# Reordering the graph stage and carrying two normalizations into the tropical stage

**Profiler page.** The page is one execution under the profiler, slowest core; times in us unless marked ns, Lnnn a source line. Parts: engine busy times, 40 slices in busy tenths (PEclk is TensorE's granted clock), DMA queues, the critical chain, the costliest instruction groups (busy, mean ns, idle before and its releaser), DMA issues. The chain is left out here.

```text
span 1989.2 us, 22228 instructions; the slowest of 8 cores (1971.8 to 1989.2 us)
## 1 busy us (share of the span) xinstructions
PE 1796.7 (90%) x6710; PEld 672.8 (34%) x6710; DVE 1871.2 (94%) x2771; ACT 1771.6 (89%) x1990; POOL 1550.1 (78%) x1174
## 2 busy tenths in 40 slices
PE   5789599999999999999999999999999998789999
PEld 4667422222222222222222222222222222244456
DVE  5787499999999999999999999999999999599998
ACT  3555399999999999999999999999999994499995
POOL 4566299999999989999999999999999999411111
PEclk9978689999999999999999999999999997699999
DMA  7265378988888889999995567556556756244646
GB/s 152 70 187 164 109 174 193 196 184 186 188 186 179 183 189 209 217 237 214 212 220 149 144 171 170 145 146 168 148 150 170 184 146 158 70 101 90 146 85 138
DMA packets 216648, 324.68 MB, mean 163 GB/s; under 512 B 41536, under 2 KB 89280, under 8 KB 216384
## 3 DMA queue, kind: packets, MB, share of 16 engines
q1 hardware_dynamic: 210128, 305.43, 63.7%
q0 software_dynamic: 6400, 17.83, 4.8%
HBM read 275.74 MB, written 37.49 MB: 157 GB/s over the span
## 5 line engine op out<-in xcount | busy, mean ns | idle before, releaser
L1506 DVE SCALAR_TENSOR_TENSOR t_vchain<-row,cut,t_vchain 128x512 f32<-128x512 f32 x2159 | 1436.4, 750 | 7.7 <-PE t_vchain L1435 2.6
L1486 ACT ACTIVATE t_achain<-t_achain 128x1024 f32<-128x1024 f32 x1530 | 1404.1, 1117 | 2.8 <-PE t_achain L1435 2.7
L1435 PE MATMUL t_achain<-xop,awt 128*128 128x512 bf16 x3072 | 933.6, 386 | 91.3 <-ACT t_achain L1486 4.1
L1418 POOL TENSOR_TENSOR t_gbest<-t_gbest,t_grow 128x1536 f32<-128x1536 f32 x255 | 876.4, 3437 | 42.5 <-DMA t_grow<-dxg_scratch 13.7
L1435 PE MATMUL t_vchain<-xop,vwt 128*128 128x512 bf16 x2176 | 746.8, 386 | 6.9 <-DVE t_vchain L1506 4.2
L1423 POOL TENSOR_SCALAR t_gbest<-t_gbest,wt 128x512 f32<-128x512 f32 x765 | 514.1, 687 | 26.0
L1435 PEld LDWEIGHTS t_achain<-xop,awt 128*128 128x128 bf16 x3072 | 177.6, 97 | 758.3 <-ACT t_achain L1486 725.2
L1435 PEld LDWEIGHTS t_vchain<-xop,vwt 128*128 128x128 bf16 x2176 | 213.2, 98 | 307.7 <-DVE t_vchain L1506 74.2
L1669 POOL DMA_DIRECT2D f_cl<-f_gate x15 | 12.9, 858 | 169.1 <-DVE f_gate L1923 169.1
L1853 ACT ACTIVATE f_piece<-f_t,coef 128x1024 f32<-128x1024 f32 x96 | 115.1, 1235 | 0.0
L1718 PE MATMUL f_chain<-f_t,diag 128*128 128x512 f32 x192 | 93.2, 609 | 16.5 <-ACT f_chain L1859 14.0
(11 more groups left out here) (132 smaller groups left out, 1022.5 us busy)
## 6 DMA issues: line engine op xcount, KB each, us to landing
row<-dxv_scratch SPq DMA_DIRECT2D x640, 256.0 KB, 5.9
t_grow<-dxg_scratch SPq DMA_DIRECT2D x255, 256.0 KB, 6.2
dxv_scratch<-n_dx SPq DMA_DIRECT2D x8, 1024.0 KB, 9.3
f_t<-t_scratch SPq DMA_DIRECT2D x16, 512.0 KB, 4.6
dxv_scratch<-dxv_scratch SPq DMA_DIRECT2D x15, 512.0 KB, 9.7
f_cvx<-f_ccv POOLq DMA_DIRECT2D x15, 512.0 KB, 6.7
f_cl<-f_gate POOLq DMA_DIRECT2D x15, 512.0 KB, 4.6
t_scratch<-t_vout SPq DMA_DIRECT2D x17, 256.0 KB, 6.3
```

Of the source, the lines that this page charges most:

```text
L1418: pool.tensor_tensor(gbest[:], old, differences, ALU.add).then_inc(g_moved, 1)
L1435: mm = pe.matmul(chain[:, lo:hi], weights, xop[:, u * HALF // UNIT, begin + lo:begin + hi], start=first, stop=True, skip_group_check=True)
L1486: act.activation(chain, chain, ACT.Relu).then_inc(a_relued, 1)
L1506: dve.scalar_tensor_tensor(chain, x, cut, chain, ALU.max, ALU.max).then_inc(v_maxed, 1)
```

**Timings so far.**

| what | value |
|---|---|
| median of the runs | 1993.77 us (1992.71 to 1994.83) |
| profiled execution | 1991.01 us |
| its span (core 2, slowest of 1971.8 to 1989.2) | 1989.2 us |
| VectorE busy | 1871.2 us, 94% |
| TensorE busy | 1796.7 us, 90% |
| ScalarE busy | 1771.6 us, 89% |
| GpSimd busy | 1550.1 us, 78% |

**Task.**

```python
# x: (64, 256, 256), adj: (64, 256, 256); per core T = 2048 tokens of D = 256, F = 1024
def gnn(x, adj, eps, W1, b1, rms_w, W2, b2):
    agg = eps * x + einsum('bnm,bmd->bnd', adj, x)
    h = agg @ W1 + b1
    h = silu(h * rsqrt(mean(h**2) + 1e-6) * rms_w)
    return h @ W2 + b2

def ffn(x, Wt, bt, ...):
    t = max(x[:, None, :] + Wt[None], axis=-1) + bt      # tropical product, T x 1024 maxima over 256
    trop = s * max(t*sl_cvx + of_cvx) + (1 - s) * min(t*sl_ccv + of_ccv)
    g = sigmoid(x @ Wg + bg)
    return (g * trop + (1 - g) * gelu(x @ Wc + bc)) @ Wd + bd

x = x + gnn(layernorm(x), adj, ...)      # x1
x = x + ffn(layernorm(x), ...)
```

**Patch.** The normalization helpers move into a class `Norm` that both stages use; it has a PSUM bank of its own in the graph stage (before, it shared `ps_a` with the aggregation) and takes the fourth v chain's bank, unused in the first three v runs, in the tropical stage. Within the graph stage GpSimd's half of the multiply by `rs` goes to VectorE, its fills of `xop` and its diagonals go to ScalarE, the statistics of x are taken a step earlier, and the parts of the normalization sit at other places of each engine's program. Steps 6 and 7 (NT - 2 and NT - 1) are finished in the tropical stage.

```diff
@@ stage_gnn, SyncE
                 first_rows(0, ROWS_EARLY // 2)
                 s.load_first_grow(sp)
                 store(NI - 2, 0)
-                store_norm(NI - 2)
                 first_rows(ROWS_EARLY // 2, ROWS_EARLY)
                 store(NI - 1, 1)
-                store_norm(NI - 1)
@@ stage_gnn, GpSimd
                 def step(i, hh, par):
+                    add_bias(i, hh, par)
                     for f in range(1, FT):
...
-                        if f == 3 and late(i):
-                            differences(i - 3)
+                        if f == 5 and late(i):
+                            norm.differences(pool, i - 3)
...
-                    pool.memset(s.xop[SEL:P, i], 1.0).then_inc(const_set, 1)
...
-                        diagonal(i - 1)
...
-                    values = h[:, par, FT // 2:]
-                    pool.tensor_tensor(values, values, rs[:].unsqueeze(1).to_broadcast([P, FT // 2, W]), ALU.mult)\
-                        .then_inc(v_pool_done, 1)
...
-                for j in range(NI - 3, NI):
-                    differences(j)
-                diagonal(NI - 1)
+                norm.differences(pool, NI - 3)
@@ stage_gnn, TensorE
-                        if f == 4 and late(i):
-                            turn_norm(i - 3, 0)
+                        if f == 6 and late(i):
+                            norm.turn(pe, i - 3, 0)
...
-                    if late(i):
-                        turn_norm(i - 3, 1)
                     if not is0(i):
                         project(i - 1, 1 - par, 0, range(FT - 2))
                     squares(i)
                     if not is0(i):
                         project(i - 1, 1 - par, 0, range(FT - 2, FT))
+                    if late(i):
+                        norm.turn(pe, i - 3, 1)
                     if not last:
-                        if late(i):
-                            pe.wait_ge(rest_done, i - 2)
                         aggregate(i + 1, 1 - par)
...
-                for j in (NI - 2, NI - 1):
-                    for k in range(2):
-                        turn_norm(j, k)
@@ stage_gnn, ScalarE
+                        if f == 2 and late(i - 1):
+                            norm.middle(act, i - 4)
+                        if f == FT - 1 and late(i):
+                            norm.turned_x(act, i - 3)
...
-                    if not last:
-                        x_root(i + 1)
+                    if is0(i):
+                        x_root(1)
...
                     act.activation(root[:], var[:], ACT.Sqrt).then_inc(root_done, 1)
                     if late(i):
-                        middle(i - 3)
+                        norm.turned_dx(act, i - 3)
+                    if i < NI - 2:
+                        x_root(i + 2)
                     if not last:
                         aggregates(i + 1)
+                    act.activation(s.xop[SEL:P, i], ones[SEL:P, 0:1].to_broadcast([P - SEL, s.T]), ACT.Identity)\
+                        .then_inc(const_set, 1)
+                    if not is0(i):
+                        diagonal(i - 1)
                     for f in range(FT):
                         silu(i, par, f)
...
-                norm_root(NI - 2)
-                turned_dx(NI - 3)
-                middle(NI - 3)
-                for j in (NI - 2, NI - 1):
-                    turned_x(j)
-                    turned_dx(j)
-                    if j == NI - 2:
-                        norm_root(NI - 1)
-                    middle(j)
+                norm.norm_root(act, NI - 2)
+                norm.turned_dx(act, NI - 3)
+                norm.middle(act, NI - 3)
+                diagonal(NI - 1)
@@ stage_gnn, VectorE
                     if not last:
                         normalise(i + 1, hh + par, 1 - par)
...
+                    if not early(i):
+                        for k in range(1, FINISH):
+                            finish(i - 2, hh - 1, par, k)
...
+                    if i < NI - 2:
+                        for k in range(TT + 2):
+                            x_stats(i + 2, hh + 1, par, k)
...
                     newton_rsqrt(dve, (tmp[:, 0], tmp[:, 1]), rs[:], var[:], root[:], rs_done, at + 1)
                     dve.wait_ge(sq_done, (i + 1) * FT)
-                    values = h[:, par, 0:FT // 2]
-                    dve.tensor_tensor(values, values, rs[:].unsqueeze(1).to_broadcast([P, FT // 2, W]), ALU.mult)\
-                        .then_inc(v_done, 1)
-                    if late(i):
-                        lowest(i - 3)
-                    if not early(i) and not last:
-                        norm_rs(i - 2)
+                    for k in range(2):
+                        values = h[:, par, k * (FT // 2):(k + 1) * (FT // 2)]
+                        dve.tensor_tensor(values, values, rs[:].unsqueeze(1).to_broadcast([P, FT // 2, W]), ALU.mult)\
+                            .then_inc(v_done, 1)
...
-                for k in range(FINISH):
-                    finish(NI - 1, NI // 2 - 1, 1, k)
-                remainder(NI - 2)
-                norm_rs(NI - 1)
-                lowest(NI - 2)
-                for k in range(TT):
-                    norm_tile(NI - 1, 1, k)
-                remainder(NI - 1)
-                lowest(NI - 1)
+                finish(NI - 1, NI // 2 - 1, 1, 0)
@@ stage_tropical
+    TURNED_AT = (2, 4, 7, 10, 12, 15)
+    for n, rows in enumerate(TURNED_AT):
+        loads.append((v_ends[v_last(rows)], "turned", n))
-        vout = [sb(f"t_vout{g}", [P, VW]) for g in range(V_CHAINS)]
+        vout = [s.x1[:, k].rearrange("p t d -> p (t d)") for k in range(2)] + [s.ndx[:], s.nxT[:].rearrange("p c w -> p (c w)")]
+        norm.bank = vchain[V_CHAINS - 1][:]
@@ stage_tropical, SyncE
-                s.store_parts(sp, T // STEP - 1)
+                    elif what == "turned":
+                        (norm.store_turned, norm.store_differences, norm.store_parts)[n % 3](sp, NT - 2 + n // 3)
@@ stage_tropical, GpSimd
+                norm.differences(pool, NT - 2)
                 for d in range(D):
+                    if d == 3:
+                        norm.differences(pool, NT - 1)
@@ stage_tropical, TensorE
+                norm.turn(pe, NT - 2, 0)
+                turns = {4: (NT - 2, 1), 14: (NT - 1, 0), 20: (NT - 1, 1)}
                 for side, p, bank in pe_order:
+                    if side == "a" and bank == 0 and p in turns:
+                        norm.turn(pe, *turns[p])
@@ stage_tropical, ScalarE
+                norm.norm_root(act, NT - 1)
+                norm.turned_x(act, NT - 2)
                 act.activation(s.warm[:], s.eps[:], ACT.Gelu).then_inc(warm_done, 1)
...
+                                if p == 3:
+                                    norm.turned_dx(act, NT - 2)
+                                elif p == 6:
+                                    norm.middle(act, NT - 2)
+                                elif p == 13:
+                                    norm.turned_x(act, NT - 1)
+                                elif p == 19:
+                                    norm.turned_dx(act, NT - 1)
+                                elif p == 22:
+                                    norm.middle(act, NT - 1)
@@ stage_tropical, VectorE
+                for k in range(norm.FINISH - 1):
+                    norm.stats(dve, NT - 1, 1, k)
                 for p, (r, q, g) in enumerate(v_passes):
+                    if p == 4:
+                        norm.norm_rs(dve, NT - 1)
+                    elif p == 11:
+                        norm.remainder(dve, NT - 2)
+                    elif p == 16:
+                        norm.lowest(dve, NT - 2)
+                        for t in range(norm.TT):
+                            norm.norm_tile(dve, NT - 1, 1, t)
+                    elif p == 33:
+                        norm.remainder(dve, NT - 1)
+                    elif p == 39:
+                        norm.lowest(dve, NT - 1)
```

More of the change, by code:

```diff
@@ L294, in newton_rsqrt, with __init__, sb, sem @@
     return at + 5
+class Norm:
+    STATS = 2 * (STEP // P) + 1
+    FINISH = STEP // P + 3
+    def __init__(self, s, ctx):
+        def sb(name, shape, dt=F32):
+            return ctx.enter_context(s.nc.sbuf_tensor(name, shape, dt))
+        def sem(name):
+            return ctx.enter_context(s.nc.semaphore(name))
+        self.s, self.D, self.TT = s, s.D, STEP // P
+        D, TT = self.D, self.TT
+        self.stat, self.aggr = sb("g_stat", [P, TT, 6]), sb("g_aggr", [P, TT, 2])
+        self.nvar, self.nroot, self.nrs = sb("n_var", [P, TT]), sb("n_root", [P, TT]), sb("n_rs", [P, TT])
+        self.ntmp = sb("n_tmp", [P, 2, TT])
+        self.nxn = sb("n_xn", [P, TT, D + 1])
+        self.rest = self.nxn[:, :, 0:D]
+        self.x1_done, self.stat_done = sem("g_x1_s"), sem("g_stat_s")
+        self.nroot_done, self.nrs_done = sem("n_root_s"), sem("n_rs_s")
+        self.nxn_done, self.ndx_done, self.turned = sem("n_xn_s"), sem("n_dx_s"), sem("n_turned")
```

(126 more changed lines are left out.)

150 lines of the change are left out of this document (48 added, 102 removed).

**Predicted.** It took a serial hand-over alone to bound the stage border: 12 to 13 us earlier there, about 8 us kept after carried work, plus 6 us in graph steps, makes 14 us. Forecast 1980 us, range 1968 to 1991.

**After the run.** The kernel needs nearly the same time, 0.28% more.

The changed kernel is slower by 0.28%: 1998.58 us, the median of 43 runs, against 1992.74 us of 42 runs of the kernel before beside them; the ratio is 1.0028, 95% interval 1.0017 to 1.0039. Its profiled execution took 1997.19 us, with a span of 1995.4 us on the slowest core. Some executions of either kernel are disturbed and some per cent longer; they are left out of the ratios.

The account below looks back on a forecast made before the run.

Parts of the forecast that it names:

- The graph steps: Graph stage: 0.7 to 1 us saved a step, 6 us in all, less ScalarE's fills and diagonals.
- the wait of 1.06 us: Late graph steps: TensorE, busy for most of each, waited 1.06 us for the normalised x.
- The prediction's other side: In-order queues hold TensorE and row loads, ScalarE's added work delays SiLU: 24 us lost against 8 saved, 2010 us; no own chance.
- The border: Between graph and tropical stages: serial hand-over shortened, first maxima at 238 to 239 us, 12 to 13 us earlier.
- The carried work: Tropical stage's first rows: remainders, roundings, tiles and root chain cost VectorE about 4.5 us, ScalarE about as much.
- the 2.84 us of the same rounding: Graph steps: rounding beside GpSimd's multiply took 2.84 us against 0.69 us alone, counted towards the steps' saving.

**Why the prediction was wrong.**

It forecast 1980 us, 14 us faster; measured was a ratio of 1.0028 (1.0017 to 1.0039), 5.6 us slower than 1992.7 us. The main cause is one hand-over in the graph stage. The new order has VectorE write the lowest part of the normalised x after its fourth bias addition of a step, and for that ScalarE must have rounded the middle part, which it does only after its third square; that square waits for GpSimd, and the first two are late behind the SiLU. So in step 6 VectorE stood 1.47 us and TensorE 2.05 us on the slowest core; over all cores VectorE stood 8.4 us in steps 4 to 7 together, and 0 us in the kernel before. With that rounding put one square earlier and nothing else changed, VectorE's wait fell to 2.9 us, and the last sum of x1 came at 224.5 us instead of 232.2 (means of the cores), 7.6 us earlier and more than the 5.3 us that the graph stage had lost. The mean span of all cores over the runs agrees: 1981.5 us against 1985.7 us of the changed kernel (standard errors 1.3 and 0.4 us). The ratio of that kernel, 1.0017 (0.9970 to 1.0063), is too wide to decide. Steps 4 to 7 are the ones with this hand-over; steps 1 to 3 got 8.3 us shorter.

**The graph steps, forecast 6 us faster, were 5.3 us slower: the step that failed.** The prediction saw what would leave VectorE and the wait of 1.06 us that would go, and summed those as if each operation could be set at its new place for nothing. It did not follow where the moved operations now stood in each engine's queue and which wait would end last there. This step is 11 of the 19 us between forecast and measurement. With the old order and only two normalizations carried over, the last x1 sum was at 226.6 us, as before (226.9), so this loss belongs to the new order. The prediction's other side named late SiLUs through ScalarE's fills and diagonals, at 3 us a step; with those left in place and the rounding moved, the loss was gone, so they were a part of the lateness at most. Even then the graph steps were 2.4 us faster and not 6: where two bias additions had followed each other after 1.0 us, a rounding and a tile now stand between them.

**The border, forecast 12 to 13 us shorter, was 9.3 us shorter (22.8 to 13.5 us, from the last x1 sum to the first v maximum).** The mechanism was right: the block ends when SyncE has issued its last loads. The mis-sized term was that issuing. The prediction left SyncE's second four row loads at what they took before, 2.6 us in the mean of the cores. In the changed kernel, where the stores of step 6 no longer stand between them and the first four, they took 4.9 us (6.94 us on the slowest core); with the new graph order and those stores put back they took 2.7 us. That is 2.3 of the 3 us that are missing. With the four issued in the tropical stage the stretch was 8.3 us, and the chains lost nothing.

**The carried work, forecast at 4.5 us of VectorE, cost 9.4 us.** The prediction priced each operation at its time in an otherwise idle stretch, 0.69 us. Among the first rows GpSimd works almost without a break, and the roundings of the two lowest parts took 3.4 us together in the mean of the cores, the root chain 1.7 and the tiles 1.7 us; the two remainders, with an input in PSUM, kept to 0.69 us each. That is 8.2 us, and the rest are waits. The trace of before had a sign of it, and the prediction read it for one side only: it counted the 2.84 us of the same rounding beside GpSimd's multiply (it ended 0.55 us after that multiply) as time to be won in the graph stage, and did not ask what stands beside it in the tropical stage. With the two roundings on GpSimd instead, one of VectorE's tiles was held for 3.6 us and the chains won 0.7 us only. With the old graph order and two normalizations carried over the kernel took 1.0004 of before (0.9991 to 1.0017): 9 us saved at the border, 9 us paid in the chains.

**What stays open.** The new graph order with nothing carried over has its last v maximum at 1701.4 us by its trace, 4 us later than the kernel before, but its timed ratio was 0.9979 (0.9951 to 1.0007). The late x1 sum recurs in the traces of all four kernels with that order and the late rounding (230.3 to 232.2 us), and the ratio of 1.0004 with the carrying over alone fits them. But over its runs the mean span of all cores was 1981.7 us, against 1981.1 us before (standard error 0.7 us each), and the traced execution was the longest of its eight. So that the new order costs 5 us rests on traces of one execution each; by the runs each half alone costs about 0.5 us and both together about 5, and that is unexplained. What ScalarE's fills and diagonals and VectorE's second multiply cost by themselves was not tried.

With the rounding one square earlier and the four loads later, the same design took 0.9974 of before (0.9958 to 0.9990), or 4.5 us less of mean span: faster, and still only a third of the forecast gain. Those two places cost about 10 us; the rest of the miss is what the carried work and the steps that are still longer cost.

**What to carry to other kernels.**

When work moves to another place of an in-order queue, follow the new place backwards through every engine before adding up the durations: which operation must have ended, and what stands ahead of that one. Price a moved operation at what it takes beside its new neighbours, and at a block's end look at the queue that issues loads: loads that the next stage needs only later can be issued there. And read single stages in the traces of all cores: here a point of a stage had a standard error of about 1 us, where the ratio of 10 runs had an interval of 6 to 9 thousandths, 11 to 19 us. A trace is one execution all the same, so average the spans of all cores over the runs beside it: that mean had a standard error of 0.6 to 1.3 us, and it did not bear out one of the traces.

**What the runs showed of the hardware.**

Some VectorE operations whose inputs all lie in SBUF were held until GpSimd's operation had ended. With the roundings of the lowest parts on GpSimd, a 256-column tensor_scalar of 0.41 us took 3.58 to 3.59 us in eight of eight cores, beside an addition of 3.42 us. It ended 0.15 us after that addition each time. The 512-column rounding took from 0.68 to 3.69 us in the changed kernel, and where it took over 2 us it ended 0.55 us after GpSimd's addition; the 512-column remainder with one input in PSUM took 0.68 to 0.69 us in all eight cores, and the chain's maxima, also with one input in PSUM, kept to 0.74 to 0.76 us throughout. The kernel before had one of them in a graph step, where an operation on 128x2 elements, 0.17 us elsewhere, took 1.64 us and ended with GpSimd's fill (timeline of before, two engines):

```profile
177.65 1.80 POOL L583 MEMSET xop<- 32x2048 bf16 x1
177.84 1.64 DVE L288 TENSOR_SCALAR g_xtmp<-g_xtmp 128x2 f32<-128x2 f32 x1
...
184.82 3.39 POOL L592 TENSOR_TENSOR g_h<-g_h,g_rs 128x1024 f32<-128x1024 f32 x1 [3.33 <-DVE g_rs L291]
```

The last row is GpSimd's multiply, which ends at 188.21 us; the rounding of 2.84 us beside it started at 185.91 us and ended at 188.75 us.

The Trainium skill, SBUF — State Buffer, section "SBUF: two separate sides", says that VectorE and GpSimd share a pair of ports as an exclusive lock held for a whole instruction, and that VectorE operations need it in a 2-port mode, or with two inputs in SBUF while the GpSimd operation reads SBUF. These rows agree: held operations end 0.03 to 0.55 us after GpSimd's, and those with an input in PSUM are untouched.

A 256 KB row load cost SyncE 0.51 us to issue when it stood alone, and four took 2.54 us; the next four took up to 7.2 us when they followed closely and 2.4 to 3.5 us when six stores stood between, and, where eight were issued behind four other loads, the eight took 10.48 us, 1.3 us each. 256 KB in 1.3 us are about 200 GB/s, and the slices of the changed kernel's page go up to 233 GB/s: it looks as if issuing then goes at the pace of the transfers. That was not tried by itself.
